# Turning the negated row maxima of an attention group: one 16-row matmul and a 16x128 copy, or four 4-row matmuls and a 4x512 copy

### What is the reference?

```python
# layer 0: latent attention, 16 heads of 8, causal, rope; FFN: top 2 of 8 experts
scores = einsum('bhqd,bhkd->bhqk', q, k) / sqrt(8)        # causal mask
out0   = softmax(scores) @ v @ W_o
# layer 1: 16 heads of 8 with modulated scores, then two attentions of 4 heads of 32
ctx    = 0.3 * softmax(scores * mod) @ v + 0.7 * mha(xn, 4 heads, ca)
ctx    = 0.85 * ctx + 0.15 * mha(ctx, 4 heads, mc)
out1   = ctx @ Wo
# layer 1 FFN: silu(x w1) * (x w2), two gelu layers of 512, down to 128
```

### Which lines change?

The columns of `negmax` are laid out by chunk and then head, instead of by head and then chunk. In place of one matmul with 16 weight columns against the identity (out 16x128), `max_rows` issues four with 4 weight columns each, into four 128-column stretches of bank `M` (out 4x512). VectorE's copy to `mrow` then takes 4 partitions of 512 elements instead of 16 partitions of 128, and the DMA reads for each head one row of 1 KB instead of four rows of 256 bytes. The number of DMAs stays. The element count stays too.

```diff
-        mrow = pack[64:64 + GH * NC, 0:P].bitcast(F16).rearrange("g (k t) -> g k t", t=P)
+        mrow = pack[64:64 + GH, 0:T].bitcast(F16).rearrange("g (k t) -> g k t", t=T)
-        negmax = sb("negmax", [P, 2, GH * NC], F16)
+        negmax = sb("negmax", [P, 2, NC, GH], F16)
                 def max_rows(g):
                     pe.wait_ge(sem("max"), 16 * (g.n + 1))
                     own("m", "mrow", g.n)
-                    mm(M, slice(0, P), negmax[:, g.n % 2, :], ident16[:, :], True, True, rows_=slice(0, GH * NC)) \
-                        .then_inc(sem("m_full"), 1)
+                    for c in range(NC):
+                        last = mm(M, ch(c), negmax[:, g.n % 2, c, :], ident16[:, :], True, True, rows_=slice(0, GH))
+                    last.then_inc(sem("m_full"), 1)
...
                             v.tensor_tensor_reduce(scr[:, s, 0:kw], psum[:, SCO + s, 0:kw], mask_row[:, T - kw:T],
-                                                   -1.0, 3e38, ALU.add, ALU.min, negmax[:, g.n % 2, NC * h + c:NC * h + c + 1]) \
+                                                   -1.0, 3e38, ALU.add, ALU.min, negmax[:, g.n % 2, c, h:h + 1]) \
                                 .then_inc(sem("max"), 1)
                         else:
-                            v.tensor_reduce(negmax[:, g.n % 2, NC * h + c:NC * h + c + 1], psum[:, SCO + s, 0:kw], AX.X, ALU.max,
+                            v.tensor_reduce(negmax[:, g.n % 2, c, h:h + 1], psum[:, SCO + s, 0:kw], AX.X, ALU.max,
                                             negate=True).then_inc(sem("max"), 1)
                 def max_out(g):
                     full(dve, "m", "mrow", g.n)
                     if g.n >= 2:
                         dve.wait_ge(sem(f"qmax{g.n % 2}"), QMAX[g.n - 2])
-                    v.tensor_copy(mrow[:, g.n % 2, :], psum[0:GH * NC, M, 0:P]).then_inc(sem("m_taken"), 1)
+                    v.tensor_copy(mrow[:, g.n % 2, :], psum[0:GH, M, :]).then_inc(sem("m_taken"), 1)
                 def max_row(g):
                     taken(sp, "m", "mrow", g.n)
                     if main(g):
-                        sp.dma_start(qs[3:P:32, g.gr, :].rearrange("h (c t) -> h c t", t=P), mrow[:, g.n % 2, :]) \
-                            .then_inc(sem(f"qmax{g.n % 2}"), 16)
+                        sp.dma_start(qs[3:P:32, g.gr, :], mrow[:, g.n % 2, :]).then_inc(sem(f"qmax{g.n % 2}"), 16)
                     else:
                         for h in range(MH):
-                            sp.dma_start(qc[96:97, h, :].rearrange("o (c t) -> o c t", t=P), mrow[NC * h:NC * h + NC, g.n % 2, :]).then_inc(sem(f"qmax{g.n % 2}"), 16)
+                            sp.dma_start(qc[96:97, h, :], mrow[h:h + 1, g.n % 2, :]).then_inc(sem(f"qmax{g.n % 2}"), 16)
```

### What does the profiler show before the change?

How to read it: one execution, slowest core, us unless ns; L and a number is a source line. 1 busy time by engine, 2 the same in 40 slices (tenths; PEclk the granted TensorE clock), 3 DMA queues, 4 the chain that set the end, 5 groups by cost and what they waited for, 6 DMA issues and landing times.

```text
span 1746.1 us, 33697 instructions
## 1 busy us (share of the span) xinstructions
PE 1500.9 (86%) x11337; PEld 647.9 (37%) x11337; DVE 1220.5 (70%) x3199; ACT 1035.7 (59%) x2258; POOL 810.3 (46%) x728
## 2 busy tenths in 40 slices
PE   2685798899889988999889988999899998889875
PEld 1352452245333543345333543345333533232221
DVE  5554578667885789768985789668886678477532
ACT  2372474657557765677557765677567765736532
POOL 5156346425644457355635456355634452513142
PEclk9997697999999999999999999999999999979976
DMA  6751451136211542136212532136212630201010
GB/s 226 250 158 60 144 160 38 46 87 184 81 48 49 151 122 76 46 92 182 65 45 68 158 107 65 46 104 169 67 42 74 175 92 18 61 13 37 1 37 7
DMA packets 138876, 159.35 MB, mean 91 GB/s; under 512 B 15744, under 2 KB 100304, under 8 KB 137808
## 3 DMA queue, kind: packets, MB, share of 16 engines
q1 hardware_dynamic: 134608, 148.79, 29.2%
q0 software_dynamic: 4096, 8.40, 1.6%
HBM read 115.96 MB, written 40.85 MB: 90 GB/s over the span
## 4 chain that ended last, share of the span: by engine, by line
PE 55%; DVE 20%; issue 9%; ACT 6%; POOL 5%; DMA 3%; SPq 2%; POOLq 0%; DVEq 0%; ACTq 0%
PE banks L438 52%; DVE negmax L838 9%; ACT probs L1187 2%; ACT hm L1256 2%; POOL h_lo L1441 1%; DVE xs L1006 1%; DVE h L1071 1%; PE banks L694 1%; POOL xslots L1375 1%; DVE h L1066 1%; DMA qkc<-relm 1%; DMA xslots<-kp 1%; PE banks L647 1%; ACT L1187 1%; DVE xn L859 1%
## 5 line engine op out<-in xcount | busy, mean ns | idle before, releaser
L1187 ACT ACTIVATE probs<-banks 128x512 f32<-128x512 f32 (+3 forms) x1216 | 581.1, 534 | 370.9 <-PE banks L438 361.1
L838 DVE TENSOR_REDUCE negmax<-banks 128x1 f16<-128x512 f32 x768 | 492.6, 684 | 134.8 <-PE banks L438 130.6
L834 DVE CUSTOM_DVE_ANT_0 scr<-banks,mask_row 128x384 bf16<-128x384 f32 (+3 forms) x512 | 230.0, 486 | 172.6 <-PE banks L438 171.0
L438 PE MATMUL banks<-kp,qs 32*128 32x512 f16 (+3 forms) x1024 | 241.7, 361 | 63.1 <-DMA kp<-relk 27.5
L438 PE MATMUL banks<-probs,vp 128*32 128x512 f32 (+3 forms) x2048 | 237.4, 537 | 1.4 <-POOL probs L1353 1.4
L438 PE MATMUL banks<-qs,kp 32*128 32x512 f16 (+3 forms) x1024 | 216.0, 350 | 22.3 <-ACT probs L1187 15.9
L1381 POOL TENSOR_TENSOR hl<-hm,hh 128x512 f16<-128x512 f32 x120 | 140.1, 1167 | 151.2 <-DVE hh L1001 151.2
L1401 POOL TENSOR_TENSOR psums<-psums,probs 128x1024 f32<-128x1024 f32 x64 | 149.0, 2352 | 112.2 <-PE banks L438 112.2
L1256 ACT ACTIVATE hm<-banks,wt 128x128 f32<-128x128 f32 x480 | 137.5, 375 | 81.1 <-PE banks L438 80.3
L1441 POOL TENSOR_TENSOR h_lo<-h,h_hi 128x512 f16<-128x512 f32 x96 | 112.1, 1187 | 149.4 <-DVE h_hi L1079 100.8
L438 PE MATMUL banks<-qkc 97*128 97x512 f16 (+1 forms) x512 | 169.3, 402 | 12.9 <-DMA qkc<-pack 3.9
(11 more groups left out here) (209 smaller groups left out, 2414.7 us busy)
## 6 DMA issues: line engine op xcount, KB each, us to landing
wt<-wexp SPq DMA_DIRECT2D x120, 258.0 KB, 3.0
wt<-wexp SPq DMA_DIRECT2D x120, 256.0 KB, 2.9
qkc<-relm SPq DMA_DIRECT2D x96, 128.0 KB, 3.2
qs<-relq SPq DMA_DIRECT2D x64, 128.0 KB, 2.6
kp<-relk SPq DMA_DIRECT2D x64, 128.0 KB, 2.9
relm<-halves SPq DMA_DIRECT2D x32, 256.0 KB, 2.2
xg<-xslots SPq DMA_DIRECT2D x24, 256.0 KB, 2.9
yslots<-yv SPq DMA_DIRECT2D x24, 256.0 KB, 3.7
```

What stands on the lines that cost most here:

```text
L438: return nc.tensor.matmul(psum[rows_, bank, cols_], lhsT, rhs, start=start, stop=stop)
L834: v.tensor_tensor_reduce(scr[:, s, 0:kw], psum[:, SCO + s, 0:kw], mask_row[:, T - kw:T], -1.0, 3e38, ALU.add, ALU.min, negmax[:, g.n % 2, ...
L838: v.tensor_reduce(negmax[:, g.n % 2, NC * h + c:NC * h + c + 1], psum[:, SCO + s, 0:kw], AX.X, ALU.max, negate=True).then_inc(sem("max"), 1)
L1187: a.activation(keys(g, c)[:, 2 * pair + s, q0:T], psum[:, TRA + s, q0:T], ACT.Exp, scale=SCALE[main(g)]).then_inc(sem("exp"), 1)
```

### What were the times without the change?

| | before |
|---|---|
| median of 3 runs | 1750.05 us (1746.36 to 1751.34) |
| time of the profiled execution | 1747.81 us |
| span in the profile | 1746.1 us |
| TensorE matmul (PE) busy | 1500.9 us (86%), 11337 matmuls |
| VectorE (DVE) busy | 1220.5 us (70%) |
| ScalarE (ACT) busy | 1035.7 us (59%) |
| GpSimd (POOL) busy | 810.3 us (46%) |
| chain that ended last | PE 55%, DVE 20%, issue 9%, ACT 6%, POOL 5%, DMA 3%, SyncE queue 2% |
| mean granted TensorE clock | 0.945 of full speed |

### What was expected?

TensorE was taken to bound the kernel, busy for 86% of the span. About 8 us of matmuls and 7 us of copy on the path sum to +15 us, hence 1765, taken as 1764 us; range 1751 to 1778 us.

### What happened to the run time?

Slower: a run takes 0.8% more time than it did.

| | before | after |
|---|---|---|
| median | 1750.05 us (8 runs, 1746.36 to 1756.51) | 1764.93 us (8 runs, 1762.17 to 1767.42) |
| ratio | | 1.008, 95% interval 1.0065 to 1.0094 |
| span in the profile | 1746.1 us | 1761.7 us |
| PE matmuls | 11337, busy 1500.9 us | 11577, busy 1513.6 us |
| DVE busy | 1220.5 us | 1250.3 us |

The change made the kernel 0.8% slower, +14.9 us by the medians (14.0 by the ratio, 11.4 to 16.5 by its interval). The other engines kept their busy time, ScalarE 1035.7 to 1037.5 us, GpSimd 810.3 to 810.7.

What follows compares the result with a forecast made beforehand.

Steps and rivals of the forecast that it cites:

- The direction and the sum: Whole kernel: work added to TensorE and VectorE, none removed, +15 us; chances slower 0.72, within 0.3% 0.20, faster 0.08.
- The prices of the instructions: Per group: VectorE's copy to `mrow` grows from 0.28 to 0.68 us; each added TensorE matmul costs 0.056 us.
- The share of VectorE's 32 us: 80 longer copies add 32 us; a fifth to a quarter, 7 us, on the path, delaying next reductions and scores.
- The share of TensorE's 13.5 us: Three added matmuls in each of 80 groups make 13.5 us; about 60%, 8 us, on the path.
- The DMA: Fewer, longer rows, issued four steps before the row is needed: should land early either way and give nothing back.

### Why was the prediction right, and where a step was off?

**The direction and the sum.** The forecast was a slower kernel at 1764 us, from 15 us of added path; it measured 1764.93 us against 1750.05, +14.9 us, ratio 1.008 (1.0065 to 1.0094). The main cause of the loss is the longer copy of the row maxima on VectorE, 682 ns instead of 282, 80 times: with it alone the kernel lost 8.1 us (5.6 to 10.5). The three added matmuls a group are the smaller part: with them alone it lost 3.3 us (0.9 to 5.8). With both, and the old DMA, it lost 11.9 us (8.2 to 15.6), which agrees with their sum, 11.4, and is not distinguishable from the whole change. The forecast of 15 us was put together from 7 us for the copy and 8 us for the matmuls. It measured 8.1 and 3.3, so that 1764 came out to within 1 us is partly luck.

**The prices of the instructions.** A longer copy of 0.28 + 0.40 = 0.68 us was forecast from two passes over PSUM of other widths; it took 0.682, with 4 partitions and equally with 16. An added matmul was forecast at 0.056 us; three took 0.39 - 0.22 = 0.17. The Trainium skill, in "VectorE: DVE Perf Modes", section "The TRN2 errata — SBUF-src ops pay a fixed extra latency per instruction", gives a VectorE pass from PSUM to SBUF as 120 cycles plus the elements of a partition divided by the speed-up of its mode, at 0.96 GHz; at one element a cycle that is, as an estimate, 258 and 658 ns here. The measured growth of 400 ns for 384 elements agrees, and the copies are some 24 ns longer at either width. The Trainium skill, in "TensorE: Matmul & The Clock Gate", section "Wait — 56ns, not 53.3ns?", gives 55.6 ns from start to start for 128 columns at 2.4 GHz; the trace agrees with 0.056 us.

**The share of VectorE's 32 us.** A fifth to a quarter on the path was forecast, 7 us, because VectorE held 20% of the chain that ended last; 8.1 was measured. The amount was right; the reason for the share and the place were right only in part. Cut at the copies, one stretch for a group, the trace shows no even share: with the longer copy alone, three of seven groups in a row (686 to 819 us of the trace before, 132.25 us) lost the whole 0.40 us, three lost 0.04 or less and one 0.23, and the seven together, all at full clock, lost 1.49 of 7 x 0.40 = 2.80 us, about half. Over a whole launch the loss was a quarter. As to the place, the prediction named the next reductions and with them the next scores. The waits of TensorE's weight loads for the reductions did not grow in sum (174.9 + 59.8 = 234.7 us before, 173.0 + 56.3 = 229.3 after). This sum mixes two effects: the added matmuls alone brought it down to 222.5, and the copy alone up to 236.0. In two of the three kinds of groups where the copy costs its whole 0.40 us, what comes next on VectorE is the pass that empties the bank of layer 1's FFN (`h`), and TensorE waits for that one. These waits grew by more, by 5.3 us with the copy alone. Before, then with the copy alone (us in total, times, longest):

```profile
PEld banks L438 <- DVE h L1066: 25.7, 24, 1.9
PEld banks L438 <- DVE h L1071: 21.8, 33, 1.3
```

```profile
PEld banks L439 <- DVE h L1068: 28.9, 24, 2.0
PEld banks L439 <- DVE h L1073: 23.9, 33, 1.7
```

The timeline at such a place, before: copy, `h`, and TensorE's next weight load with its idle time.

```profile
901.21 0.28 DVE L845 CAST pack<-banks 16x128 f16<-16x128 f32 x1
901.53 0.75 DVE L1071 TENSOR_SCALAR h<-banks,cols 128x512 f32<-128x512 f32 x1
902.33 0.10 PEld L438 LDWEIGHTS banks<-h_hi,w_hi 128*128 128x128 f16 x1 [1.34 <-DVE h L1071]
```

After the change:

```profile
904.01 0.68 DVE L846 CAST pack<-banks 4x512 f16<-4x512 f32 x1
904.73 0.75 DVE L1072 TENSOR_SCALAR h<-banks,cols 128x512 f32<-128x512 f32 x1
905.53 0.10 PEld L438 LDWEIGHTS banks<-h_hi,w_hi 128*128 128x128 f16 x1 [1.58 <-DVE h L1072]
```

With the longer copy alone the same load waited 1.75 us, and with the matmuls alone 1.19:

```profile
904.50 0.10 PEld L439 LDWEIGHTS banks<-h_hi,w_hi 128*128 128x128 f16 x1 [1.75 <-DVE h L1073]
```

```profile
906.73 0.10 PEld L438 LDWEIGHTS banks<-h_hi,w_hi 128*128 128x128 f16 x1 [1.19 <-DVE h L1072]
```

So the copy adds 0.41 us to a wait that is there already (1.34 to 1.75), and the added matmuls use 0.15 to 0.17 of it up and cost nothing. In the third kind, in layer 0, the next reductions do follow the copy, as forecast, and the next user of the shared bank, a matmul on `osb`, starts later too. Before, then after the change:

```profile
788.31 0.28 DVE L845 CAST pack<-banks 16x128 f16<-16x128 f32 x1
...
788.63 0.42 DVE L834 CUSTOM_DVE_ANT_0 scr<-banks,mask_row 128x256 bf16<-128x256 f32 x1
...
788.74 0.63 PE L694 MATMUL banks<-const,osb 128*128 128x128 f32 x4
```

```profile
790.64 0.68 DVE L846 CAST pack<-banks 4x512 f16<-4x512 f32 x1
...
791.35 0.42 DVE L835 CUSTOM_DVE_ANT_0 scr<-banks,mask_row 128x256 bf16<-128x256 f32 x1
...
791.46 0.63 PE L695 MATMUL banks<-const,osb 128*128 128x128 f32 x4 [0.50 <-DVE pack L846]
```

Where the copy is hidden, the trace shows VectorE's own idle time shrinking instead: in one such group the reductions that followed had sat idle for 0.84 us waiting for TensorE before, and for 0.44 after.

```profile
1119.95 0.69 DVE L838 TENSOR_REDUCE negmax<-banks 128x1 f16<-128x512 f32 x1 [0.84 <-PE banks L438]
```

```profile
1125.68 0.69 DVE L839 TENSOR_REDUCE negmax<-banks 128x1 f16<-128x512 f32 x1 [0.44 <-PE banks L438]
```

That it is VectorE's time, and not the later hand-over of the shared bank, was shown by a kernel that kept the short copy and put a reduction of 0.467 us behind the hand-over: it lost 5.4 us (2.1 to 8.8), as much as the longer copy within the intervals. In the third kind of group (14.20 us long before) it lost 0.39 us, although the matmul on the shared bank started 0.42 us after the copy had begun, as before (0.43), and not 0.82 us as after the change:

```profile
792.57 0.28 DVE L846 CAST pack<-banks 16x128 f16<-16x128 f32 x1
...
792.99 0.63 PE L695 MATMUL banks<-const,osb 128*128 128x128 f32 x4
793.25 0.42 DVE L835 CUSTOM_DVE_ANT_0 scr<-banks,mask_row 128x256 bf16<-128x256 f32 x1
```

**The share of TensorE's 13.5 us.** 60% was forecast, 8 us. This is the term of the sum that was mis-sized: with the matmuls alone the kernel lost 3.3 us (0.9 to 5.8). The share of 60% did hold for a larger dose, twelve added matmuls a group, which cost 32 of 54 us. Over seven groups in a row at full clock in both traces the three matmuls cost 0.47 of 7 x 0.168 = 1.18 us. They show where TensorE has no wait left, as in a group where it was busy for 17.65 of 17.65 us, and vanish ahead of a wait for VectorE.

**The DMA.** Nothing given back was forecast. The kernel with both added costs and the old rows of 256 bytes took 134.16 us over those seven groups, the changed kernel with rows of 1 KB 134.15.

**What stays open.** Over those seven groups the change costs 1.90 us, 0.27 a group, which over 80 groups would be 22 us, and it measured 14.9. Cut over the whole launch, the two traces show where the difference lies. Of the 79 stretches from one copy to the next, 58 ran at full clock both before and after (1074.5 us before), and there the change costs 15.9 us, again 0.27 a stretch. The other 21, where the clock fell in at least one of the two traces, came out 1.0 us shorter in sum, and single ones differ by -4.6 to +2.5 us. One kind shows how: the stretch between the first and second group of layer 1's 16 heads. Where it ran at full clock in both traces, it is as long after as before. These are that stretch in batches 2 and 3 before, then after (start:end and length in us, busy us of PE, PEld, DVE, ACT and POOL, granted clock, DMA share, GB/s):

```profile
661.66:686.46 24.80, 19.93 (x125) 6.84 (x123) 24.14 (x60) 12.53 (x23) 19.32 (x15) 1.00 0.27 76
854.62:880.55 25.93, 21.40 (x125) 7.81 (x123) 24.43 (x59) 12.54 (x23) 20.43 (x16) 0.93 0.27 74
```

```profile
662.81:687.62 24.81, 20.13 (x128) 6.98 (x126) 24.15 (x59) 12.54 (x23) 19.33 (x15) 1.00 0.26 76
858.14:882.95 24.81, 20.14 (x128) 6.99 (x126) 24.14 (x59) 12.54 (x23) 19.33 (x15) 1.00 0.28 76
```

A clock of 0.93 in the mean of the stretch, part of it at the lower level of 1.2 GHz, goes with 1.1 us more here. It struck three of the last four such stretches in the trace before and one of four after. Whether the change makes such dips rarer or this was chance, no run here tells.

### What carries over to other kernels?

A reshaped copy is priced by the elements in each partition and not by the partitions: 16x128 took 282 ns, 4x512 and 16x512 both 682. When two engines each get a little more work in a tightly coupled loop, cut the trace at a repeated instruction and ask group by group which of them is waiting: here one engine's addition counted where the other's was hidden, so the two small costs added up instead of hiding each other. And look at what stands next in the queue behind the longer instruction, not only at the work it belongs to: in two of three kinds of groups the cost came out at the FFN's bank, and in one at the scores.

### What did the runs show of the hardware that was not expected?

- A cast from SBUF to SBUF of 16x512 on VectorE, with nobody waiting for its result, cost 65 us in 80 places (ratio 1.0374, 1.0345 to 1.0402). It lasted 408 ns in the median and up to 3018 ns, its mean was 982, and long ones lay over GpSimd instructions. A reduction from SBUF at the same place lasted 467 to 470 ns everywhere and cost 5.4 us. The Trainium skill, in "SBUF — State Buffer", section "Who interferes with whom", says that a VectorE cast whose operands allow it can take the port pair that VectorE shares with GpSimd, that the one that comes second is blocked for the whole of the other's instruction, and that a reduction on trn2 never contends. The long casts over GpSimd's work and the reduction that stayed at 467 to 470 ns agree with it.
- Fewer, longer rows did not mean fewer packets. The DMAs of the maxima went from rows of 256 bytes to rows of 1 KB, and the DMA packets of the launch from 138876 to 139646, those under 512 bytes from 15744 to 16256. With the old DMA and both added costs they stayed at 138878 and 15744. It cost no time that the seven groups show (134.16 us with the old rows, 134.15 with the new).
- One profiled execution can lie further from the median than a small change is worth: the kernel with the matmuls alone had a span of 1756.3 us in its profile, +10.2 against the profile before, and a median of 1753.12, +3.0. The mean granted clock does not put the executions in order: three of its twelve, at 0.925 to 0.928, took 1750.4 to 1750.8 us, and the profiled one, at 0.939, took 1758.1.
